# Where the product of the q and k weights is made, and how Wv is transposed, in a float32 graph-and-attention kernel

## What was changed

Wq and Wk are loaded first, ahead of adj, tile by tile (2 MB in all). ScalarE and VectorE split them in the head, TensorE makes M from them before its first transpose of adj, ScalarE copies M out, and SyncE stores it in DRAM. In phase 1 SyncE loads Wv in 32-row blocks (16 DMAs), the first row tile of adj for phase 2 (64 DMAs of 16 KB), M, then Wq and Wk once more for the bias rows (2 DMAs), and the second row tile of adj (64 DMAs). VectorE turns Wv with four block transposes during the last phase 1 tiles. In the seam TensorE has only the bias rows and the constant; M and Wv are split in the first row tiles of phase 2.

```diff
+    m_dram = nc.dram_tensor("m_scratch", [P, DT, D], f32).ap()
 # sync
+            for e in range(DT):
+                for n, w_dram in enumerate((wq_t, wk_t)):
+                    sp.dma_start(w_tile(n, e), w_dram[:, e, :]).then_inc(w_in[e], 16)
             for q, (g, h) in enumerate(PAIRS):
                 block_in(q, g, h)
...
+            sp.wait_ge(m_ready, DT)
+            sp.dma_start(m_dram[:, :, :], M_raw[:, :, :]).then_inc(m_stored, 16)
             sp.wait_ge(lo_ready, NT // 2 * NQ)
-            for n, w_dram in enumerate((wq_t, wk_t, wv_t)):
-                for h in range(2):
-                    sp.dma_start(W[:, 2 * n + h, 0:2 * D].rearrange("p (t d) -> p t d", t=2),
-                                 w_dram[:, 2 * h:2 * h + 2, :]).then_inc(w_in, 16)
+            for t in range(DT):
+                for b in range(4):
+                    sp.dma_start(wv_blocks(t)[32 * b:32 * b + 32, :, :],
+                                 w_v[t * P:(t + 1) * P, b * P:(b + 1) * P].rearrange("(i g) k -> i g k", g=4)).then_inc(wv_in, 16)
+            def a_first_load(m):
+                for b in range(4):
+                    for q in range(NQ):
+                        for g in range(4):
+                            sp.dma_start(a_first(m, q)[32 * b:32 * b + 32, :].rearrange("i (c g k) -> i g c k", c=QT, g=4)[:, g],
+                                         adj[m * P + 32 * g:m * P + 32 * g + 32, q * D:(q + 1) * D]
+                                         .rearrange("i (c b k) -> b i c k", b=4, k=32)[b]).then_inc(a_first_in[m], 16)
+            a_first_load(0)
+            sp.wait_ge(m_stored, 16)
+            for a in range(0, DT, 2):
+                sp.dma_start(W[:, 4 + a // 2, 0:2 * D].rearrange("p (a d) -> p a d", a=2), m_dram[:, a:a + 2, :]).then_inc(m_in, 16)
+            sp.wait_ge(lo_ready, (NT - 4) * NQ)
+            for n, w_dram in enumerate((wq_t, wk_t)):
+                sp.dma_start(W[:, DT * n:DT * n + DT, 2 * D:3 * D], w_dram[:, :, :]).then_inc(w_again_in, 16)
+            a_first_load(1)
             sp.wait_ge(ring_used, RING2)
...
 # tensor: ahead of the first transpose of adj
+            for e in range(DT):
+                pe.wait_ge(w_lo_ready, 2 * e + 2)
+                for a in range(DT):
+                    last = three(Z[a][:, :], features(w_hi(0, e), a), features(w_lo(0, e), a), w_hi(1, e), w_lo(1, e),
+                                 e == 0, e == DT - 1)
+                    if e == DT - 1:
+                        last.then_inc(wprod_done, 1)
...
 # tensor: the seam
-            pe.wait_ge(u_ready, FIRST)
-            m_product(0)
             pe.wait_ge(bsum_lo_ready, 2)
...
-            pe.wait_ge(u_ready, NT - 1)
+            pe.wait_ge(u_ready, FIRST)
             pe.wait_ge(bqk_ready, 1)
-            nc.tensor.matmul(Y[0][:, 0:1], ones, bqk[:, :], start=True, stop=True).then_inc(wsmall_done, 1)
-            m_product(1)
-            m_product(2)
+            nc.tensor.matmul(Z[0][:, 0:1], ones, bqk[:, :], start=True, stop=True).then_inc(wsmall_done, 1)
...
-            m_product(3)
-            for a in range(DT):
-                pe.wait_ge(wprod_lo, a + 1)
-                for e in range(DT):
-                    last = nc.tensor.transpose(Z[a][:, e * P:(e + 1) * P], features(w_tile(2, e), a), ident[:, :])
-                last.then_inc(wprod_done, 1)
-            pe.wait_ge(u_ready, NT)
 # scalar: ahead of the head's loop
+            for e in range(DT):
+                act.wait_ge(w_in[e], 32)
+                for n in range(2):
+                    nc.scalar.activation(w_hi(n, e), w_tile(n, e), ACT.Copy).then_inc(w_hi_ready, 1)
+            for a in range(DT):
+                act.wait_ge(wprod_done, a + 1)
+                nc.scalar.activation(by_tile(M_raw[:, a, :]), by_feature(Z[a][:, :]), ACT.Copy, scale=SCALE).then_inc(m_ready, 1)
 # vector: ahead of the head's loop
+            for e in range(DT):
+                for n in range(2):
+                    dve.wait_ge(w_hi_ready, 2 * e + n + 1)
+                    nc.vector.tensor_tensor(w_lo(n, e), w_tile(n, e), w_hi(n, e).bitcast(f32), ALU.subtract).then_inc(w_lo_ready, 1)
 # vector: the last tiles of phase 1
-            phase1(NT - 4, 0, [(bias_row, 0, t) for t in range(DT)])
-            phase1(NT - 3, 1, [(bias_row, 1, t) for t in range(DT)])
-            phase1(NT - 2, 0, [(weight_lo, 0, t) for t in range(DT)])
-            phase1(NT - 1, 1, [(weight_lo, 1, t) for t in range(DT)])
-            bias_row_lo(0)
-            bias_row_lo(1)
-            ones_and_bqk()
+            phase1(NT - 4, 0, [(wv_turn, 0), (wv_turn, 1)])
+            phase1(NT - 3, 1, [(bias_row, 0, t) for t in range(DT)] + [(wv_turn, 2)])
+            phase1(NT - 2, 0, [(bias_row, 1, t) for t in range(DT)] + [(wv_turn, 3)])
+            phase1(NT - 1, 1, [(ones_and_bqk,), (bias_row_lo, 0), (bias_row_lo, 1), (a_blocks, 0, 0, 0), (a_blocks, 0, 1, 0)])
+            a_lo(0, 0)
             u_lo(NT - 1, 1)
+            a_lo(0, 1)
+            a_blocks(0, 2, 0)
...
             dve.wait_ge(wsmall_ready, DT + 2)
-            for m in range(2):
-                phase2(m, m)
-            with dve.Fori(1, NT // 2 - 1) as i:
+            a_lo(0, 2)
+            a_blocks(0, 3, 0)
+            wv_lower(0)
+            wv_lower(1)
+            a_lo(0, 3)
+            a_blocks(1, 0, 1)
+            wv_lower(2)
+            a_lo(1, 0)
+            a_blocks(1, 1, 1)
+            wv_lower(3)
+            a_blocks(1, 2, 1)
+            phase2(1, 1, [(m_lower, M_ORDER[0]), (m_lower, M_ORDER[1])])
+            phase2(2, 0, [(m_lower, M_ORDER[2])])
+            phase2(3, 1, [(m_lower, M_ORDER[3])])
+            with dve.Fori(2, NT // 2 - 1) as i:
```

More of the change, by code:

```diff
@@ L39, in build @@
     wk_t = w_k.rearrange("(t p) d -> p t d", p=P)
-    wv_t = w_v.rearrange("(t p) d -> p t d", p=P)
     x1_dram = nc.dram_tensor("x1_scratch", [N, D], f32).ap()
+    m_dram = nc.dram_tensor("m_scratch", [P, DT, D], f32).ap()
     BASE = (nc.sbuf_base + 31) // 32 * 32
@@ L128, in build @@
     W_r = at("W_r", [P, NT // 2, N], f32r, REG_S + 64 * KB)
-    def w_place(tensor, n, t):
-        return tensor[:, 2 * n + t // 2, (t % 2) * D:(t % 2 + 1) * D]
     def by_feature(tile):
@@ L143, in w_tile, with w_hi, m_back, a_first @@
     def w_tile(n, t):
-        return w_place(W, n, t)
+        return H0[:, NT // 2 + DT * n + t, :]
+    def w_hi(n, t):
+        return G_hi[:, DT * n + t, :]
     def w_lo(n, t):
-        return w_place(W_r, n, t)
-    def w_hi(n, t):
-        return W_r[:, DT * n + t, 2 * D:3 * D]
+        return G_hi[:, NT // 2 + DT * n + t, :]
+    M_raw = at("M_raw", [P, DT, D], f32, REG_G + 24 * KB)
+    def m_back(a):
+        return W[:, 4 + a // 2, (a % 2) * D:(a % 2 + 1) * D]
+    def a_first(m, q):
+        return W[:, 2 * m + q // 2, (q % 2) * D:(q % 2 + 1) * D]
+    M_ORDER = (0, 2, 1, 3)
+    def wv_place(t):
+        return W[:, 6 + t // 2, (t % 2) * D:(t % 2 + 1) * D]
+    def w_again(n, t):
+        return W[:, DT * n + t, 2 * D:3 * D]
+    def w_again_r(n, t):
+        return W_r[:, DT * n + t, 2 * D:3 * D]
+    def wv_blocks(t):
+        return wv_place(t).rearrange("p (g k) -> p g k", g=4)
+    def wv_turned(t):
+        return H_blk[:, :, :].rearrange("p g k -> p (g k)") if t == 0 else wv_place(t - 1)
+    bias_sums = [wrow, junk]
     def bias_sum(n):
-        return W[:, 6, n * D:(n + 1) * D]
+        return bias_sums[n][:, :]
+    def bias_hi(n):
+        return w_again_r(1 - n, 0)
     def bias_lo(n):
[L157 to L163, removed]
+        return w_again_r(1 - n, 1)
+    ones_r = w_again_r(0, 2)[:, 0:P]
+    ones = w_again(0, 2)[:, P:2 * P]
+    A_T_first = [w_again(1, 2 + q).rearrange("p (c i) -> p c i", c=QT) for q in range(2)]
+    def a_T(m, q):
+        return A_T_first[q] if isinstance(m, int) and m == 0 and q < 2 else A_T[q % 2][:, :, :]
     ctx = ExitStack()
@@ L178, in build @@
         bias_in = sem("bias_in")
-        w_in = sem("w_in")
+        w_in = [sem(f"w_in{e}") for e in range(DT)]
+        m_ready, m_stored, m_in, m_hi, m_lo = (sem(k) for k in ("m_ready", "m_stored", "m_in", "m_hi", "m_lo"))
+        a_first_in, w_again_in = [sem(f"a_first_in{m}") for m in range(2)], sem("w_again_in")
+        wv_in, wv_T, wv_hi, wv_lo = sem("wv_in"), sem("wv_T"), sem("wv_hi"), sem("wv_lo")
         arow_in = [sem(f"arow_in{i}") for i in range(2)]
@@ L206, in build @@
         wsmall_done, wsmall_ready = sem("wsmall_done"), sem("wsmall_ready")
-        wprod_done, wprod_hi, wprod_lo = sem("wprod_done"), sem("wprod_hi"), sem("wprod_lo")
+        wprod_done = sem("wprod_done")
         x1_ready, bn_ready, mv_ready, var_ready, rstd_ready, norm_ready = (
@@ L278, in _ @@
                 if h == min(g + 1, NQ - 1):
+                    if QT * g >= NT // 2:
+                        sp.wait_ge(w_lo_ready, 2 * DT)
                     sp.dma_start(H0[:, QT * g:QT * g + QT, :], x_t[:, QT * g:QT * g + QT, :]).then_inc(x_in0[g], 16)
@@ L305, in _ @@
```

(135 more changed lines are left out.)

## The computation

```python
# x: 2048 x 512, adj: 2048 x 2048, W_q, W_k, W_v: 512 x 512, all float32
def graph(h, A):                       # _L0_gnn_ref
    S = (A + A.T) * 0.5 + I
    deg = S.sum(1);  dinv = where(deg > 0, deg ** -0.5, 0)
    return (A @ (dinv[:, None] * S * dinv[None, :])) @ h

def attend(h, A):                      # _L1_gnn_ref
    q = h @ W_q.T + b_q;  k = h @ W_k.T + b_k;  v = h @ W_v.T + b_v
    z = (q @ k.T) / sqrt(512) * A
    z = where(z == 0, -10000, z)
    return relu(softmax(z) @ v)

h = relu(layernorm(x));  x = x + graph(h, adj)
h = relu(layernorm(x));  x = x + attend(h, adj)
```

## Baseline

| | before |
|---|---|
| median of 3 runs (lowest to highest) | 862.44 us (862.38 to 862.48) |
| the profiled execution's own time | 862.44 us |
| its span in the trace | 860.6 us |
| TensorE matmul busy | 841.8 us, 98% of the span |
| VectorE busy | 543.6 us, 63% |
| ScalarE busy | 256.7 us, 30% |
| GpSimd busy | 91.4 us, 11% |
| DMA read and write, mean | 111 GB/s over the span |
| the chain that ended last, by engine | PE 92%, SyncE's issues 3%, DMA 2%, VectorE 2%, GpSimd 1% |
| one piece of that chain | a transfer of adj into S, 26.67 us to 42.54 us |
| TensorE waited in the first 90 us | 12.1 us for transfers of adj, in 3 waits; 2.9 us for other engines |

### Its profile

One profiled execution on the slowest core, in us unless ns is written; L12 is line 12 of the kernel. 1 busy time (PEld: TensorE's weight loads), 2 busy tenths in 40 slices (PEclk: granted clock), 3 DMA queues, 4 the chain that ended last, 5 costly groups with the idle time before them and its releaser, 6 DMA issues.

```text
span 860.6 us, 11384 instructions
## 1 busy us (share of the span) xinstructions
PE 841.8 (98%) x3834; PEld 709.6 (82%) x3834; DVE 543.6 (63%) x1025; ACT 256.7 (30%) x508; POOL 91.4 (11%) x63
## 2 busy tenths in 40 slices
PE   4899999999999999999999999999999999999998
PEld 4787888888888888888899988888888888888886
DVE  2885533335567888888655576666663666666674
ACT  1554422234232222222212122312223122312242
POOL 0675000000002222222200000000000000000000
PEclk9999999999999999999999999999999999999999
DMA  9970004000288889986220355525555455515571
GB/s 343 387 248 0 1 1 146 0 0 0 32 140 164 169 170 169 171 167 139 74 99 0 45 107 122 119 74 123 123 122 98 74 122 122 122 59 123 123 111 50
DMA packets 175044, 95.90 MB, mean 111 GB/s; under 512 B 136864, under 2 KB 144800, under 8 KB 172960
## 3 DMA queue, kind: packets, MB, share of 16 engines
q1 hardware_dynamic: 166368, 91.51, 46.9%
q10 hardware_dynamic: 8640, 3.94, 1.7%
HBM read 66.33 MB, written 8.39 MB: 87 GB/s over the span
## 4 chain that ended last, share of the span: by engine, by line
PE 92%; SPq 3%; DMA 2%; DVE 2%; POOL 1%; issue 0%; ACTq 0%; ACT 0%
PE bank L260 30%; PE bank L262 30%; PE bank L261 30%; SPq L271 3%; DMA S<-in_adj 2%; POOL H L1337 1%; DVE S L919 0%; DVE bn L902 0%; SPq L279 0%; PE bank L419 0%; PE bank L401 0%; POOL dpow L1343 0%; PE bank L512 0%; DVE ring_lo L941 0%; DVE G_lo L946 0%
## 5 line engine op out<-in xcount | busy, mean ns | idle before, releaser
L260 PE MATMUL bank<-G_hi,ring_hi 128*128 128x512 f32 x256 | 101.9, 398 | 0.4 <-DVE G_lo L946 0.4
L262 PE MATMUL bank<-G_hi,ring_lo 128*128 128x512 f32 x256 | 99.8, 390 | 0.0
L260 PE MATMUL bank<-U,ring_hi 128*128 128x512 f32 x256 | 99.7, 389 | 0.0
L261 PE MATMUL bank<-G_lo,ring_hi 128*128 128x512 f32 x256 | 99.6, 389 | 0.0
L262 PE MATMUL bank<-HT,q_T 128*128 128x512 f32 x256 | 99.6, 389 | 0.0
L260 PE MATMUL bank<-HT,q_T 128*128 128x512 f32 x256 | 99.6, 389 | 0.0
L261 PE MATMUL bank<-HT,q_T 128*128 128x512 f32 x256 | 99.6, 389 | 0.0
L262 PE MATMUL bank<-U,ring_lo 128*128 128x512 f32 x256 | 99.6, 389 | 0.0
L261 PE MATMUL bank<-U,ring_hi 128*128 128x512 f32 x256 | 99.6, 389 | 0.0
L260 PE MATMUL bank<-V,ring_hi 128*128 128x512 f32 x256 | 99.6, 389 | 0.0
L261 PE MATMUL bank<-V,ring_hi 128*128 128x512 f32 x256 | 99.6, 389 | 0.0
(11 more groups left out here) (132 smaller groups left out, 1460.1 us busy)
## 6 DMA issues: line engine op xcount, KB each, us to landing
S<-in_adj SPq DMA_DIRECT2D x16, 1024.0 KB, 14.6
A_blk<-in_adj SPq DMA_DIRECT2D x64, 256.0 KB, 5.2
prob<-in_adj SPq DMA_DIRECT2D x15, 1024.0 KB, 4.8
P_blk<-prob SPq DMA_DIRECT2D x60, 256.0 KB, 6.3
H<-in_x SPq DMA_DIRECT2D x4, 1024.0 KB, 15.0
x_in<-in_x SPq DMA_DIRECT2D x16, 256.0 KB, 2.6
x_scratch<-x_out SPq DMA_DIRECT2D x16, 256.0 KB, 2.1
x_in<-x_scratch SPq DMA_DIRECT2D x16, 256.0 KB, 2.7
```

The costliest lines, as they stand in the source:

```text
L260: nc.tensor.matmul(pe_out, hi_l, hi_r, start=first, stop=False)
L261: nc.tensor.matmul(pe_out, hi_l, lo_r, start=False, stop=False)
L262: return nc.tensor.matmul(pe_out, lo_l, hi_r, start=False, stop=last)
```

## Timing with the edit

The edit saved 0.9% of the run time.

| | before | after |
|---|---|---|
| median | 862.41 us | 854.66 us |
| lowest to highest | 862.36 to 862.48 | 854.02 to 855.10 |
| span of the profiled execution | 860.6 us | 852.4 us |
| the profiled execution's own time | 862.44 us | 854.23 us |

The ratio after to before is 0.991, with a 95% interval of 0.989 to 0.992: 0.9% faster, 7.8 us by the medians. One more execution of the changed kernel took 1209.72 us at a mean granted clock of 0.66; it is left out here, and no run says what brought it about.

The account below looks back on a forecast made before the run. TensorE was taken to bound the kernel from about 80 us on, the load of adj the head before that. 13.4 us gained in the seam less 6.3 us lost in the head made 7.1 us: 855.3 us, range 851.0 to 859.8.

Parts of the forecast that it names:

- The seam: Between the graph products: 48 matmuls of M and 16 transposes of Wv leave TensorE's path, 13.4 of 14.63 us gained.
- the pieces put beside phase 2: Splits of Wv and M and early turning of adj fit, as each row tile leaves VectorE over a microsecond free.
- The head: Kernel start, set by the load of adj: loses 6.3 us in all, unsure between 4.5 and 10 us.
- the bytes: In the head, 2 MB of weights ahead of adj at 387 GB/s move every block of adj by 5.4 us.
- the microsecond for the additions: In the head, VectorE catching up its additions after the matmuls of M may cost another microsecond.
- The rival: SyncE's queue: 80 small DMAs at 1.5 us each delay the bias rows, ending near 915 us; slower overall given 0.07.

## Afterwards

### Why the prediction was right, and where one term was not

**The main cause.** The change takes 13.6 us of matmuls and transposes off a TensorE that never waits between the two graph products (the stretch between them went from 14.63 to 1.04 us), and pays 5.4 us for it at the start, where 2 MB of weights pass ahead of adj. 13.6 - 5.4 = 8.2 us, as the spans differ (860.6 and 852.4 us); the medians went from 862.41 to 854.66 us.

**The seam (the stretch between the two graph products) was right.** The forecast took 13.4 us off, by the starts of the matmuls and not by their busy times; 13.59 us were measured. With 16 transposes of the same size put back in the same place the kernel took 856.92 us, 2.3 us more, of which the trace shows 1.92 us at the transposes: work there costs what it takes. The 48 matmuls were not put back by themselves; that they cost their time too is read from the trace. The Trainium skill, "TensorE: Matmul & The Clock Gate", section "Back-to-back issue gap", gives N/2.4 + 2.5 ns for the isolated gap between matmuls of N columns at the upper clock and N/1.2 ns at the lower, and about 131 ns for 512 columns in a stream of weight loads and matmuls. The trace agrees at the lower (0.43 us for 512 columns against 0.427). At the upper it shows 0.23 us, a little more than the 0.216 of the isolated gap and far from 131 ns, though each matmul here has a weight load; the forecast went by the trace.

**What the forecast did not say: the seam closes only because the first rows of adj come early.** It took the pieces put beside phase 2 to fit, and they did, but did not ask what the removed matmuls had been hiding. In the kernel before, the rows of adj for the second product were issued at 230.48 us and first turned at 239.73 us, and the product of the weights lay over those 9.25 us:

```profile
239.73 0.71 DVE L864 STREAM_TRANSPOSE A_T<-A_blk 128x512 f32<-128x512 f32 x1 [1.02 <-DMA A_blk<-in_adj]
```

With these rows loaded as before and the rest as after the change, the kernel took 866.89 us, 12.2 us more than with them early: TensorE waited 10.07 us, and its clock then stood at the lower level for about 4 us more. That is slower than the kernel before. So moving 13.6 us of TensorE work away is worth nothing by itself there; the early load of these rows, 128 small DMAs, makes it worth it. Whether both row tiles have to come early was not tried.

**The head: right in its cause, a term too many.** The forecast was 5.4 us for the bytes plus about 1 us for additions that catch up after the product, 6.3 us in all. Measured were 5.4. The term that was wrong is the microsecond for the additions, which measured nothing: the plus does not hold. With the product cut to 4 matmuls and the load kept, the kernel took 854.45 us; with the load cut to a quarter and the product kept, 854.04 us; with both cut, 851.44 us; the whole change took 854.66. Either alone holds the head for nearly all of the delay, and the two do not add up: TensorE makes the product (to 19.25 us) in the time in which the bytes are late anyway, and the additions that start 12 us later than before (20.29 against 7.87 us) have caught up when the next transfer of adj that counts lands, at 47.6 us. What was shown is a maximum of two delays and not a sum: 5.4 us by bytes, and 4.5 us (the trace of the fastest execution) to 5.3 us (the median) with the product and a quarter of the bytes. The two terms missed in the same direction (13.59 us gained for 13.4, 5.4 us lost for 6.3), so the total, 7.8 us for a forecast of 7.1, is not right because errors cancelled.

**The rival did not come true.** It was that each of the 80 small DMAs in phase 1 would hold SyncE's queue for 1.5 us, so that Wq and Wk would come too late for the bias rows and the kernel would end near 915 us. The 64 DMAs of 16 KB took 30.80 us to issue, 0.48 us each, the 16 of 64 KB 10.32 us, and the second load of Wq and Wk was issued by 189.4 us, 12 us before its first use. The forecast said that their packets are a quarter as many as in a DMA of the 32 x 32 blocks. It is a sixteenth (16 KB against 256 KB, both in runs of 128 bytes), and yet the issue takes a third of the time (0.48 against 1.5 us): the price falls more slowly than the packets. The Trainium skill, "DMA: Bandwidth & Descriptors", section "Bandwidth", says of DMAs issued from GpSimd that transfers under 64 KB are dominated by their descriptors. Here SyncE issues them; the trace agrees in kind, as 64 x 16 KB in 30.80 us are 34 GB/s, where the blocks of adj in the head came at 387, but it does not tell what part descriptors have in that.

**What stays open.** With both cuts 0.9 us more was measured than two parallel delays forecast. The lower rate of the first 10 us (252 GB/s) goes that way, but with the same two small loads in front and the product kept it was 302, and why it differs was not tried. The changed kernel also spreads more from one execution to the next (1.1 us) than the kernel before (0.12 us in four executions, 0.33 in seven). With the product left out and the load kept the spread was 0.32 us; in the experiments with the whole product in the head it was 0.8 to 1.2 us, but with both cut 1.5 us, so the cause is open.

### What to carry to other kernels

Before work is taken off a gapless engine, look for the transfer that it hides: the gain is there only if what follows has its data by then. In a stage bound by loading, as this head is, work moved in cost its bytes or its engine time, whichever was longer (to within 0.9 us), and to win there both have to be made smaller; a run that cuts one alone can show nothing and mislead. One cut per suspected cost, and one run with both, tells a sum from a maximum.

### What the runs showed of the hardware that was not expected

- After a wait of 10.07 us between two dense stretches TensorE's granted clock was 0.5 (1.2 GHz): 512 columns then took 0.43 us and not 0.23 until 251.5 us, and the wait cost 1.9 us more than its length. In the changed kernel's head the matmuls start 0.43 us apart up to 9.9 us and 0.235 us apart from 10.3 us on.
- In the head of the kernel before TensorE waited 5.12 us for adj, up to 19.44 us; its granted clock was 0.50 from 18 to 24 us, and four transposes of 128 columns took 0.85 us there against 0.43 us at 25.3 us. The changed kernel has no such wait, and its granted clock from 20 to 30 us was 1.00 (0.77 before). No gain from that shows: with the product left out a wait of 5.14 us is there again, the clock from 20 to 30 us was 0.66, and the time was the same (854.45 and 854.66 us).
- Issue time on one DMA queue: 0.48 us for 16 KB in runs of 128 bytes, 0.65 us for 64 KB in runs of 512 bytes (16 in 10.32 us), 1.3 to 1.8 us for 256 KB in runs of 128 bytes, 0.34 to 0.43 us for 256 KB in whole rows of 2 KB.
